# Two cubic terms of a Runge-Kutta scan: three VectorE instructions each against one prefix scan

## What was changed

In stages 1 and 2 the state is stored three times, in places 1 to 3 of groups of four whose place 0 stays zero (`factor`). A second array (`addend`) holds in each group the cubic coefficient, 0, the linear coefficient and q1, the state at the start of the step. One `tensor_tensor_scan` (state = factor * state + addend) over 64 elements per partition leaves q1 plus the cubic in each fourth place. It stands in place of ScalarE's square and VectorE's `cubic` and `base`. The second `combine` of stages 0 and 1 writes 48 elements instead of 16, ScalarE copies q1 into `addend` once per step, and a few constants are set up at the start.

```diff
+            nc.gpsimd.memset(factor[:, :, :, :], 0.0).then_inc(horner_const, 1)
+            nc.gpsimd.memset(addend[:, :, :, :], 0.0).then_inc(horner_const, 1)
+            pool.wait_ge(horner_const, 2)
+            for i, stage in enumerate((1, 2)):
+                nc.gpsimd.memset(addend[:, i, :, 0], -0.25 * CUBIC[stage]).then_inc(horner_const, 1)
+                nc.gpsimd.memset(addend[:, i, :, 2], LINEAR[stage]).then_inc(horner_const, 1)
...
+                nc.scalar.activation(addend[:, :, :, 3], q1[:, None, :].to_broadcast([P, 2, COLS]), ACT.Copy).then_inc(q1_kept, 1)
...
                 tanh(1, now)
-                squared(1, q_act, now)
                 act.wait_ge(q_ready[1], now)
-                halved(1, q[:, 1, :], now)
+                halved(1, factor[:, 0, :, 1], now)
...
                 tanh(2, now)
-                squared(2, q_act, now)
...
-                halved(2, q[:, 2, :], now)
+                halved(2, factor[:, 1, :, 1], now)
...
+            dve.wait_ge(horner_const, 6)
+            nc.vector.tensor_scalar(addend[:, :, :, 0], addend[:, :, :, 0], cscale[:, 0:1], cscale[:, 0:1], ALU.mult,
+                                    ALU.mult).then_inc(cubic_scaled, 1)
...
+            def horner_base(s, now):
+                if s == 1:
+                    dve.wait_ge(q1_kept, now)
+                nc.vector.tensor_tensor_scan(horner[:, s - 1, :, :].rearrange("p n k -> p (n k)"),
+                                             factor[:, s - 1, :, :].rearrange("p n k -> p (n k)"),
+                                             addend[:, s - 1, :, :].rearrange("p n k -> p (n k)"), 0.0, ALU.mult,
+                                             ALU.add).then_inc(base_ready[s], 1)
...
+            def combine_thrice(s, ready):
+
+                def thrice(columns):
+                    return columns[:, :, None].to_broadcast([P, COLS, 3])
+
+                rest = horner[:, s - 1, :, 3] if s else poly[:, 0, :]
+                stt(out=factor[:, s, :, 1:4], in0=thrice(summed[:, s % 2, :]), scalar=STEP[s], in1=thrice(rest), op0=ALU.mult,
+                    op1=ALU.add if s else ALU.subtract).then_inc(ready, 1)
...
                 combine(0, q_act, act_ready[1])
-                combine(0, q2, q_ready[1])
+                combine_thrice(0, q_ready[1])
...
                 low_tanh(1, hi23, now)
-                cubic(1, q2, now)
+                horner_base(1, now)
                 nc.vector.tensor_tensor(q_sum1[:, :], q2, q1, ALU.subtract)
                 axpy(p_sum2[:, :], q2, NEXT_Q[1], p_sum1[:, :])
-                dve.wait_ge(poly_ready[1], now)
-                nc.vector.tensor_tensor(base[:, 1, :], q1, poly[:, 1, :], ALU.subtract).then_inc(base_ready[1], 1)
...
                 combine(1, q_act, act_ready[2])
-                combine(1, q3, q_ready[2])
+                combine_thrice(1, q_ready[2])
...
                 low_tanh(2, hi23, now)
-                cubic(2, q3, now)
+                horner_base(2, now)
                 axpy(p_sum3[:, :], q3, NEXT_Q[2], p_sum2[:, :])
                 if chunk:
                     drive_low(chunk, 0)
-                dve.wait_ge(poly_ready[2], now)
-                nc.vector.tensor_tensor(base[:, 2, :], q1, poly[:, 2, :], ALU.subtract).then_inc(base_ready[2], 1)
```

More of the change, by code:

```diff
@@ L138, in fhn_attention_ffn @@
         square = sb("square", [P, 4, COLS])
+        factor = sb("factor", [P, 2, COLS, 4])
+        addend = sb("addend", [P, 2, COLS, 4])
+        horner = sb("horner", [P, 2, COLS, 4])
         q_sum1 = sb("q_sum1", [P, COLS])
@@ L229, in fhn_attention_ffn @@
         high_done = sem("high_done")
+        horner_const = sem("horner_const")
+        cubic_scaled = sem("cubic_scaled")
+        q1_kept = sem("q1_kept")
         down_by_done = sem("down_by_done")
@@ L433, in _ @@
                 if now == 1:
+                    act.wait_ge(horner_const, 6)
+                nc.scalar.activation(addend[:, :, :, 3], q1[:, None, :].to_broadcast([P, 2, COLS]), ACT.Copy).then_inc(q1_kept, 1)
+                if now == 1:
                     act.wait_ge(unit_done, 1)
@@ L623, in combine @@
             def combine(s, dst, ready):
-                rest = base[:, s, :] if s else poly[:, 0, :]
+                rest = horner[:, s - 1, :, 3] if s in (1, 2) else base[:, s, :] if s else poly[:, 0, :]
                 stt(out=dst, in0=summed[:, s % 2, :], scalar=STEP[s], in1=rest, op0=ALU.mult,
+                    op1=ALU.add if s else ALU.subtract).then_inc(ready, 1)
[4 more added lines that the diff above has]
+                stt(out=factor[:, s, :, 1:4], in0=thrice(summed[:, s % 2, :]), scalar=STEP[s], in1=thrice(rest), op0=ALU.mult,
                     op1=ALU.add if s else ALU.subtract).then_inc(ready, 1)
@@ L633, in _ @@
                 q1 = trace[:, now - 2, :] if now > 1 else q0[:, :]
-                q2, q3, q4 = [q[:, s, :] for s in (1, 2, 3)]
+                q2, q3, q4 = factor[:, 0, :, 1], factor[:, 1, :, 1], q[:, 3, :]
                 chunk = now // FIRST + 1 if now % FIRST == 2 and now // FIRST + 1 < DRIVE_CHUNKS else 0
```

## What the kernel has to compute

```python
def _derivative(q, p, drive, coupling, bias):
    i_couple = jnp.tanh(q) @ coupling.T
    dq = q - q ** 3 / 3.0 - p + drive + i_couple + bias
    dp = EPSILON * (q + ALPHA - BETA * p)
    return (dq, dp)

def _rk4_step(q, p, drive, coupling, bias):
    dq1, dp1 = _derivative(q, p, drive, coupling, bias)
    dq2, dp2 = _derivative(q + 0.5 * DT * dq1, p + 0.5 * DT * dp1, drive, coupling, bias)
    dq3, dp3 = _derivative(q + 0.5 * DT * dq2, p + 0.5 * DT * dp2, drive, coupling, bias)
    dq4, dp4 = _derivative(q + DT * dq3, p + DT * dp3, drive, coupling, bias)
    q_next = q + DT / 6.0 * (dq1 + 2 * dq2 + 2 * dq3 + dq4)
    p_next = p + DT / 6.0 * (dp1 + 2 * dp2 + 2 * dp3 + dp4)
    return (clip(q_next), clip(p_next))          # 128 steps, one after the other
```

## Baseline

| | |
|---|---|
| median of 3 runs | 681.97 us |
| the profiled execution, its own time and span | 682.38 us, 680.6 us |
| VectorE busy | 564.8 us (83%), 4411 instructions |
| ScalarE busy | 321.0 us (47%), 2136 instructions |
| TensorE matmuls busy | 495.3 us (73%), 9927 instructions |
| granted TensorE clock | full in all 40 slices |
| chain that ended last | VectorE 67%, TensorE 22%, issue 7%, ScalarE 2% |

### Profiler output for the unedited kernel

One profiled execution on the slowest core, in us unless ns is written; L12 is line 12 of the kernel. 1 busy time (PEld: TensorE's weight loads), 2 busy tenths in 40 slices (PEclk: granted clock), 3 DMA queues, 4 the chain that ended last, 5 costly groups with the idle time before them and its releaser, 6 DMA issues.

```text
span 680.6 us, 27126 instructions
## 1 busy us (share of the span) xinstructions
PE 495.3 (73%) x9927; PEld 412.4 (61%) x9927; DVE 564.8 (83%) x4411; ACT 321.0 (47%) x2136; POOL 14.8 (2%) x36
## 2 busy tenths in 40 slices
PE   3566766666666667666666666676666789999998
PEld 3455555555555555555555555555555567778887
DVE  6988999899999899989998999899998963666454
ACT  4444454455555555555555555555555544461111
POOL 3200000000000000000000000000000020000000
PEclk9999999999999999999999999999999999999999
DMA  6500000000000000000000000000000000000000
GB/s 220 240 2 3 3 3 2 4 2 3 2 4 2 3 3 3 2 3 4 3 2 4 2 3 4 3 3 2 4 3 3 3 0 1 0 2 0 1 32 31
DMA packets 3877, 10.52 MB, mean 15 GB/s; under 512 B 1040, under 2 KB 2464, under 8 KB 3232
## 3 DMA queue, kind: packets, MB, share of 16 engines
q1 hardware_dynamic: 3744, 8.80, 3.4%
HBM read 7.75 MB, written 1.05 MB: 13 GB/s over the span
## 4 chain that ended last, share of the span: by engine, by line
DVE 67%; PE 22%; issue 7%; ACT 2%; DVEq 1%; DMA 0%
DVE psum L626 14%; DVE th_lo L610 8%; DVE q L626 6%; DVE poly L615 6%; PE psum L857 5%; DVE guess L605 5%; DVE trace L630 4%; DVE p_next L605 3%; PE psum L1048 3%; PE psum L1049 3%; PE psum L1050 3%; DVE p_sum L605 3%; DVE p L630 3%; DVE back L605 3%; DVE w_lo L652 2%
## 5 line engine op out<-in xcount | busy, mean ns | idle before, releaser
L857 PE MATMUL psum<-th_lo,c_hi 128*128 128x8 f16 x2048 | 137.9, 173 | 136.3 <-DVE th_lo L610 129.9
L857 PEld LDWEIGHTS psum<-th_lo,c_hi 128*128 128x128 f16 x2048 | 94.6, 107 | 182.7 <-DVE th_lo L610 165.1
L408 ACT ACTIVATE psum<-psum 128x16 f32<-128x16 f32 x512 | 86.0, 168 | 215.4 <-DVE psum L626 208.4
L864 PE MATMUL psum<-p_hi,p_diag 128*128 128x16 f16 x896 | 158.7, 177 | 33.1 <-DVE p_lo L620 33.1
L857 PE MATMUL psum<-hi,c_lo 128*128 128x8 f16 x2048 | 154.2, 168 | 0.0
L857 PE MATMUL psum<-hi,c_hi 128*128 128x8 f16 x2048 | 154.1, 168 | 0.0
L857 PEld LDWEIGHTS psum<-hi,c_lo 128*128 128x128 f16 x2048 | 121.6, 104 | 0.0
L857 PEld LDWEIGHTS psum<-hi,c_hi 128*128 128x128 f16 x2048 | 121.5, 104 | 0.0
L864 PEld LDWEIGHTS psum<-p_hi,p_diag 128*128 128x128 f16 x896 | 94.8, 106 | 43.8 <-DVE p_lo L620 43.8
L861 PE MATMUL psum<-xn,diag 128*128 128x16 f16 x1024 | 102.7, 174 | 3.0 <-DVE xn L596 3.0
L626 DVE SCALAR_TENSOR_TENSOR psum<-psum,base 128x16 f32<-128x16 f32 x384 | 70.1, 183 | 32.0 <-PE psum L857 1.0
(11 more groups left out here) (166 smaller groups left out, 1093.4 us busy)
## 6 DMA issues: line engine op xcount, KB each, us to landing
w_ffn<-in_w_gate_up_t SPq DMA_DIRECT2D x1, 2048.0 KB, 12.3
hm<-in_cond_row SPq DMA_DIRECT2D x1, 1024.0 KB, 4.6
xt<-in_x_tok SPq DMA_DIRECT2D x1, 1024.0 KB, 7.9
w_ffn<-in_w_down_t SPq DMA_DIRECT2D x1, 1024.0 KB, 14.3
out_y<-xt SPq DMA_DIRECT2D x8, 128.0 KB, 1.8
qtok<-in_x_feat SPq DMA_DIRECT2D x1, 896.0 KB, 4.9
ct<-in_coupling_t SPq DMA_DIRECT2D x1, 256.0 KB, 2.7
wqt<-in_wq_t SPq DMA_DIRECT2D x1, 256.0 KB, 5.0
```

The source lines that it names most:

```text
L408: nc.scalar.activation(th, q_act, ACT.Tanh, scale=down).then_inc(tanh_ready[s], 1)
L857: return mm(summed[:, s % 2, m * B:(m + 1) * B], part[:, k, m * P:(m + 1) * P], moving[:, k * B:(k + 1) * B], start=False, stop=stop)
L864: mm(summed[:, s % 2, :], p_diag[:, which, :], moving, start=False, stop=False)
```

## Forecast, written ahead of the run

The recurrence through combine, tanh, low part and last products was taken to set the time; 128 x 0.03 = 3.8 us in stage 2, almost nothing in stage 1, plus a few tenths for start-up, gave 686.0 us, range 682.3 to 690.5.

## Timing with the edit

The edit hardly moved the run time (+0.33%).

The kernel after takes 684.11 us (median of 8 runs, 683.3 to 684.53) against 681.95 us for the kernel before beside it (8 runs, 680.89 to 682.05): ratio 1.0033, 95% interval 1.0022 to 1.0044. It is 2.2 us slower.

The account below looks back on a forecast made before the run.

Parts of the forecast that it names:

- the wider store: Second combine, growing from 16 to 48 elements, moves onto the ring and costs 0.03 us more each time.
- next to no slack: Stage 2: tanh ends 0.03 us before the low part starts, so a later queue delays low part, products and next combine.
- the main term: Stage 2's low part, products and next combine come 0.03 us later in each of 128 steps: 3.8 us.
- The start: Start-up constants set before the steps: a few tenths of a us added.
- The scan for nothing: The scan lands in VectorE's wait before combine and ends before TensorE does, even at half rate: zero cost.
- The instructions taken out gave nothing: Two VectorE instructions and the square filled a wait before combine; removing them leaves the ring as it is.
- a gain would need combine to wait for `base`: At combine: a faster kernel was possible only if `base` held combine up, which the profile rows contradict; faster 0.10.
- The row that the forecast cited: VectorE's idle time before combine, 32.0 us over 384 instances, read as ending with TensorE's product, almost never with `base`.

## Review

### Why the prediction was right, and which step of it did not hold

The forecast was 686.0 us, slower by about 4; measured were 684.11 against 681.95, slower by 2.2.

**The main cause, as forecast: the wider store.** The second combine of stages 0 and 1, the VectorE instruction that stores the new state in SBUF, writes 48 elements instead of 16, and takes 0.20 instead of 0.17 us. In stage 2 three short instructions queue behind it on VectorE: `back` (a part of the next step's guess), the running sum of q, and the low part of tanh, which TensorE's last products of the stage wait for. The low part had next to no slack: it starts 0.23 instead of 0.20 us behind tanh's start, in the median over the steps, and products and the next combine with it. With `back` alone moved behind the low part and everything else kept, the kernel took 682.08 us, ratio to before 1.0007 (0.9998 to 1.0016). With the threefold store alone put into the kernel before, and no scan, it took 684.61 us, ratio 1.0048 (1.0034 to 1.0062). So the store, through that queue, makes the loss; the scan does not.

**The size: the main term was nearly right, and two terms were missing.** The forecast charged 128 x 0.03 = 3.8 us to stage 2. The low part is 0.034 us later there, TensorE takes it up 0.010 us sooner, and the stage grows by 0.027 us; over 119 ordinary steps that is 3.2 us. The start costs 0.2 us, which the forecast had as a few tenths. One return was not in the sum: in the seven steps where VectorE also splits a piece of drive it has no room, and there the shorter work wins 0.5 us in all (4.41 to 4.31 us for one; with the store alone and no scan it is 4.42, with the square, the cubic and the subtraction left out 4.28). The other missing term is some long single steps, which come to 1.2 us less in the profiled execution after than in the one before; their cause stays open. The sum, 1.7 us, is what these two executions differ by.

**The scan for nothing: right.** A scan takes 281 ns, and lies in VectorE's wait for TensorE's last products: it ends 0.24 us before the next combine starts. Doing every scan twice cost 2.4 us for 256 more of them, in stage 1, where combine then starts 0.40 instead of 0.38 us behind the products. The Trainium skill ("DVE: opcode table, instruction layouts, handler registers and perf-mode slots", section 6, Datapath and trigger behaviour) says that this scan runs at half throughput; the trace agrees: another VectorE instruction over 64 elements takes 217 ns in the same kernel, and the scan 64 ns more, about one nanosecond per element on top of the one that an element costs there anyway (217 ns against 170 for the low part's 16).

**The instructions taken out gave nothing: right, but for a reason read too simply.** The forecast said that the square, the cubic and the subtraction fill a wait that ends with TensorE's product. Leaving them out of the kernel before, with nothing in their place, took it to 660.59 us, which seemed to refute this. But that kernel had also lost a semaphore: its combine waited for TensorE alone. With the three instructions still out and a second semaphore to wait for, one signalled over half a microsecond earlier, it took 681.49 us, ratio to before 0.9982 (0.9973 to 0.9992). So the work itself was worth 0.7 us, and the second wait about 20. That the forecast held here was in part luck: the change happened to keep a second wait where the one for `base` had been.

**What failed was the sentence that a gain would need combine to wait for `base`, which the rows contradict.** (`base` is the subtraction's result, which combine adds to TensorE's sum.) The row that the forecast cited does not carry this: of 32.0 us idle ahead of combine it names what ended 1.8 us, and TensorE for 1.0 of them. TensorE's products did come last, but the time behind them is not all TensorE's. Combine waits for `base` and for the products; the program makes the wait for the products an instruction of its own, which starts 0.31 us behind the products' start, and combine starts 0.07 us behind that, at 0.38. Where the products' semaphore is the only one, combine itself starts at 0.31. How early the other semaphore came made no difference: with one signalled over half a microsecond ahead it was 0.38 too. The change replaced `base` by the scan and kept both waits, so this price stayed and the time hardly moved. With all work of the changed kernel kept and only the wait on the scan moved one instruction ahead, to the p sum, it took 667.7 us, ratio to before 0.9785 (0.9769 to 0.9802). The forecast number did not suffer from it, since both kernels pay; the claim that no gain could be had there did.

### What to carry to other kernels

On a ring bound by latency, count the semaphores of the instruction that closes it: let it wait for the last producer alone, and put a same-engine wait on an earlier instruction that has time. Whether it also helps to write the late wait first, so that the early one becomes the separate instruction, was not tried. A wider store is not free on an engine with idle time if a queue of short instructions stands between it and the next link of the ring; order the queue so that the link comes first. And an ablation that removes an instruction removes its semaphore too: put a settled one back before the difference is put down to the work.

### What the runs showed of the hardware

- A VectorE instruction that waited for two semaphores started 0.07 us later behind the last products than one that waited for one (0.38 against 0.31 us), though the other had been signalled long before and VectorE idled. It appears as one more instruction in the program each time (256 for 256 combines) and in no busy time. In the traces this instruction stands at the line of the wait that was written last, the one for the products, and starts when they release it, 0.31 us behind their start. The Trainium skill ("Perfetto Trace Analysis", DVE / Act Engine Instruction) has the instruction leave the wait queue when all its semaphores are satisfied, by which an early one would cost nothing. The two waits here are not on one instruction, so the runs do not test that rule. Whether the order in which the waits are written decides which of them stands apart was not tried.
- Tripling the output from 16 to 48 elements cost 0.03 us of VectorE's issue, also with reads that repeat each element three times and writes of three elements in each 16 bytes (0.11 instead of 0.08 us to the next start).
